# A graph attention block on 8 cores: the output is summed in DRAM by accumulating DMAs, one low part moves from VectorE to GpSimd, and the order of each cycle is changed

## What was changed

Before, GpSimd computed x + hid and then added relu(t) in SBUF, and SyncE stored the sum. Now, for all blocks but the last, SyncE copies x from SBUF to the output, GpSimd issues a DMA that adds hid to the output in DRAM, and later one that adds relu(t). Each of the three waits for the one before it by a semaphore. ScalarE's relu(b, g) waits for the second accumulating DMA of block b-1, and hidden_f32(b) for the first of block b-2. The last block is summed in SBUF as before. The low part of row block 0's probabilities is made on GpSimd. The order in the cycle is changed on TensorE, VectorE, ScalarE and GpSimd.

```diff
 # sync
             for c in range(B + 1):
                 if has(c) and has(c + SLOTS):
-                    sp.wait_ge(xh_done, c + 1)
+                    sp.wait_ge(hid_done, 2 * c + 2)
+                    sp.wait_ge(x_out[c % SLOTS], 16 * (c // SLOTS + 1))
                     sp.dma_start(x_sb[:, c % SLOTS, :], x[c + SLOTS]).then_inc(x_in[c % SLOTS], 16)
                 if has(c + 1):
                     move_q(c + 1)
-                if has(c - 2):
-                    sp.wait_ge(y_done, 2 * (c - 2) + 2)
-                    sp.dma_start(out[c - 2], xhy[:, (c - 2) % SLOTS, :]).then_inc(y_out[(c - 2) % SLOTS], 16)
+                if has(c + 2) and c + 2 < LAST:
+                    copy_x(c + 2)
+            def copy_x(b):
+                sp.wait_ge(x_in[b % SLOTS], 16 * (b // SLOTS + 1))
+                sp.dma_start(out[b], x_sb[:, b % SLOTS, :]).then_inc(x_out[b % SLOTS], 16)
 # tensor
             for c in range(1, B):
                 energies(c, 0)
-                energies(c, 1)
                 if has(c - 2):
                     attend(c - 2, T - 1)
+                energies(c, 1)
                 attend(c - 1, 0)
                 if has(c + 1):
                     project_q(c + 1, 0)
                 energies(c, 2)
+                if has(c - 2):
+                    transform(c - 2, 1)
                 attend(c - 1, 1)
                 energies(c, 3)
-                if has(c - 2):
-                    transform(c - 2, 1)
-                project_u(c, 0)
-                energies(c, 4)
-                attend(c - 1, 2)
-                energies(c, 5)
-                attend(c - 1, 3)
                 if has(c + 1):
                     project_q(c + 1, 1)
+                attend(c - 1, 2)
+                energies(c, 4)
+                attend(c - 1, 3)
+                project_u(c, 0)
+                energies(c, 5)
                 attend(c - 1, 4)
                 energies(c, 6)
+                transform(c - 1, 0)
                 project_u(c, 1)
                 energies(c, 7)
                 attend(c - 1, 5)
-                transform(c - 1, 0)
                 attend(c - 1, 6)
 # vector
                     low_ut(c - 1, 0)
                 row_max(c, 0)
-                row_max(c, 1)
                 if has(c - 2):
                     low_ut(c - 1, 1)
+                    invert_colsum(c - 2, T - 2)
+                row_max(c, 1)
                 if has(c + 2):
                     both_stats(c + 2)
...
-                low_prob(c, 0)
 # scalar
             def hidden_f32(b):
                 act.wait_ge(norm_done, b + 1)
+                if b >= 2:
+                    act.wait_ge(hid_out[b % 2], 16 * (b // 2))
...
             def relu(b, g):
...
-                    act.wait_ge(y_done, 2 * (b - 1) + g + 1)
+                    act.wait_ge(y_out[(b - 1) % SLOTS], 16 * ((b - 1) // SLOTS + 1))
 # gpsimd
             def add_hidden(b):
...
-                pool.tensor_tensor(xhy[:, s, :], x_sb[:, s, :], hid[:, b % 2, :], ALU.add).then_inc(xh_done, 1)
+                if b == LAST:
+                    pool.tensor_tensor(last_y[:, :], x_sb[:, b % SLOTS, :], hid[:, b % 2, :], ALU.add).then_inc(xh_done, 1)
+                else:
+                    pool.wait_ge(x_out[b % SLOTS], 16 * (b // SLOTS + 1))
+                    pool.dma_start(out[b], hid[:, b % 2, :], accum_op=ALU.add).then_inc(hid_out[b % 2], 16)
+            def finish(b):
+                pool.wait_ge(relu_done, 2 * b + 2)
+                pool.wait_ge(hid_out[b % 2], 16 * (b // 2 + 1))
+                pool.dma_start(out[b], act_t[:, :, :], accum_op=ALU.add).then_inc(y_out[b % SLOTS], 16)
...
                 if has(c + 1):
                     low_hidden(c + 1)
                     add_hidden(c + 1)
+                low_prob(c, 0)
                 if has(c - 2):
-                    finish(c - 2, 0)
+                    finish(c - 2)
+                low_prob(c, 1)
                 high_prob(c, 2)
+                low_prob(c, 2)
                 if has(c + 2):
                     layer_norm(c + 2)
-                low_prob(c, 1)
                 scale_u(c, 0)
-                low_prob(c, 2)
                 low_prob(c, 3)
                 low_prob(c, 4)
-                if has(c - 2):
-                    finish(c - 2, 1)
```

More of the change, by code:

```diff
@@ L48, in gnn_block @@
     SPLIT = 5
+    PARTS = 2
     QUARTER = N // 4
@@ L74, in gnn_block @@
         x_sb = sb("x_sb", [P, SLOTS, N])
-        xhy = sb("xhy", [P, SLOTS, N])
+        last_y = sb("last_y", [P, N])
         hid = sb("hid", [P, 2, N])
@@ L159, in gnn_block @@
         x_in = [sem(f"x_in{i}") for i in range(SLOTS)]
+        x_out = [sem(f"x_out{i}") for i in range(SLOTS)]
+        last_out = sem("last_out")
+        hid_out = [sem(f"hid_out{i}") for i in range(2)]
         y_out = [sem(f"y_out{i}") for i in range(SLOTS)]
@@ L202, in gnn_block @@
         pool_hi_done = sem("pool_hi_done")
-        dve_lo_done = sem("dve_lo_done")
         pool_lo_done = sem("pool_lo_done")
@@ L254, in lo_written @@
         def lo_written(b, n):
-            return (pool_lo_done, 4 * (b - 1) + n) if n else (dve_lo_done, b)
+            return pool_lo_done, SPLIT * (b - 1) + n + 1
         def halves(g):
@@ L290, in move_q @@
                                      q_mov[rest * D:(rest + 1) * D, b % 2, halves(g)]).then_inc(q_moved[g], 16)
+            def copy_x(b):
+                sp.wait_ge(x_in[b % SLOTS], 16 * (b // SLOTS + 1))
+                sp.dma_start(out[b], x_sb[:, b % SLOTS, :]).then_inc(x_out[b % SLOTS], 16)
+            copy_x(0)
+            copy_x(1)
             for c in range(B + 1):
                 if has(c) and has(c + SLOTS):
-                    sp.wait_ge(xh_done, c + 1)
+                    sp.wait_ge(hid_done, 2 * c + 2)
+                    sp.wait_ge(x_out[c % SLOTS], 16 * (c // SLOTS + 1))
                     sp.dma_start(x_sb[:, c % SLOTS, :], x[c + SLOTS]).then_inc(x_in[c % SLOTS], 16)
@@ L307, in _ @@
                 if i == 0:
-                    sp.wait_ge(y_done, 2 * LAST + 1)
+                    sp.wait_ge(y_done, 1)
                 else:
                     sp.wait_ge(last_y_done, i)
-                sp.dma_start(out[LAST][:, piece], xhy[:, LAST % SLOTS, piece]).then_inc(y_out[LAST % SLOTS], 16)
+                sp.dma_start(out[LAST][:, piece], last_y[:, piece]).then_inc(last_out, 16)
             for s in range(SLOTS):
-                stores = B // SLOTS + (len(pieces) - 1 if s == LAST % SLOTS else 0)
-                sp.wait_ge(y_out[s], 16 * stores)
+                sp.wait_ge(y_out[s], 16 * (LAST // SLOTS + (s < LAST % SLOTS)))
+            sp.wait_ge(last_out, 16 * len(pieces))
         @block.tensor
@@ L353, in attend @@
                         if m == 0 and n % HB == 0:
-                            pe.wait_ge(ut_hi_done, 2 * (b - 1) + n // HB + 1)
-                            pe.wait_ge(ut_lo_done, 2 * (b - 1) + n // HB + 1)
+                            pe.wait_ge(ut_hi_done, PARTS * (b - 1) + n // HB + 1)
+                            pe.wait_ge(ut_lo_done, PARTS * (b - 1) + n // HB + 1)
                         if m == 0:
@@ L596, in add_c @@
                                          ALU.mult, ALU.add).then_inc(u_raw_done, 1)
-            def low_prob(b, n):
-                dve.wait_ge(*hi_written(b, n))
-                dve.tensor_tensor(prob_lo(b, n), wide[:, n, :], prob_hi(b, n), ALU.subtract).then_inc(dve_lo_done, 1)
             def low_ut(b, g):
                 blocks = split_half(g)
-                dve.wait_ge(ut_hi_done, 2 * (b - 1) + g + 1)
+                dve.wait_ge(ut_hi_done, PARTS * (b - 1) + g + 1)
                 dve.scalar_tensor_tensor(ut_lo[:, b % 2, blocks, :], ut[:, b % 2, blocks, :], 2.0 ** SHIFT,
@@ L720, in _ @@
                 row_max(c, 0)
-                row_max(c, 1)
                 if has(c - 2):
                     low_ut(c - 1, 1)
+                    invert_colsum(c - 2, T - 2)
+                row_max(c, 1)
                 if has(c + 2):
                     both_stats(c + 2)
-                if has(c - 2):
-                    invert_colsum(c - 2, T - 2)
+                row_max(c, 2)
+                row_max(c, 3)
+                invert_colsum(c - 1, 0)
+                if has(c + 1):
+                    split_q(c + 1, 0)
+                row_max(c, 4)
+                invert_colsum(c - 1, 2)
+                if has(c + 1):
+                    split_q(c + 1, 1)
                 if has(c + 2):
                     aggregate(c + 2)
[L730 to L734, removed]
-                add_c(c, 0)
-                row_max(c, 4)
-                invert_rowsum(c, 0)
-                row_max(c, 5)
-                low_prob(c, 0)
-                if has(c + 1):
-                    split_q(c + 1, 1)
-                invert_colsum(c - 1, 2)
+                row_max(c, 5)
+                invert_rowsum(c, 0)
+                add_c(c, 0)
                 row_max(c, 6)
@@ L761, in _ @@
```

(59 more changed lines are left out.)

## The program it belongs to

```python
# per batch block b: x[b] is (C=128, N=1024); wv = wt = adj (128 x 128)
h = jnp.maximum(_layernorm(x, axis=-1), 0.0)
x_q = jnp.einsum('dc,bcn->bnd', wq, h)
x_k = jnp.einsum('dc,bcn->bdn', wq, h)
attn = softmax(jnp.einsum('bnd,bdm->bnm', x_q, x_k), axis=-1)
attn = attn / (1e-9 + attn.sum(axis=1, keepdims=True))
x_v = jnp.einsum('dc,bcn->bdn', wv, h) + bv[None, :, None]
x_r = jnp.einsum('bdn,bnm->bdm', x_v, attn)
t = jnp.einsum('dc,bcn->bdn', wt, h - x_r) + bt[None, :, None]
t = (t - bn_mean) * rsqrt(bn_var + 1e-5) * gamma + beta      # per channel
return x + h + relu(t)
```

## Where the time went without the edit

| what | value |
|---|---|
| time, median of 3 runs (lowest to highest) | 386.38 us (386.29 to 386.47) |
| profiled execution: its time; span of the slowest core | 386.12 us; 384.4 us |
| busy over the span: PE, DVE, ACT, POOL | 92%, 89%, 86%, 85% |
| chain that ended last: PE, DVE, issue | 88%, 5%, 4% |
| PE at L359, idle "issue" before it | 12.7 us in 14 waits |
| DVE low part of row block 0 (L600) | 15 times, mean 1999 ns |
| granted TensorE clock, mean | 0.984 |
| store of one block by SyncE, 512 KB, issue to landing | 4.0 us (median of 15) |

### Its profile

How to read it: one execution, slowest core, us unless ns; L and a number is a source line. 1 busy time by engine, 2 the same in 40 slices (tenths; PEclk the granted TensorE clock), 3 DMA queues, 4 the chain that set the end, 5 groups by cost and what they waited for, 6 DMA issues and landing times.

```text
span 384.3 us, 9299 instructions; the slowest of 8 cores (383.2 to 384.4 us)
## 1 busy us (share of the span) xinstructions
PE 353.5 (92%) x3639; PEld 288.7 (75%) x3639; DVE 343.1 (89%) x692; ACT 329.2 (86%) x578; POOL 325.9 (85%) x255
## 2 busy tenths in 40 slices
PE   7566999989898998989899898989999898999995
PEld 2234888878787787878788787878878787888894
DVE  4987989999999999999999999999999998989811
ACT  3568889989898999989899998989999898979523
POOL 4466898989999998989999898999989899876811
PEclk9966999999999999999999999999999999999999
DMA  6212020040302103030301203030100101010111
GB/s 162 72 55 70 8 64 9 9 116 9 111 12 83 38 27 100 9 109 16 111 9 55 70 9 111 16 111 7 65 9 9 61 9 56 9 65 2 55 56 57
DMA packets 8253, 19.51 MB, mean 51 GB/s; under 512 B 1552, under 2 KB 3984, under 8 KB 8208
## 3 DMA queue, kind: packets, MB, share of 16 engines
q1 hardware_dynamic: 8064, 18.81, 15.9%
q10 hardware_dynamic: 144, 0.09, 0.1%
HBM read 8.54 MB, written 8.39 MB: 44 GB/s over the span
## 4 chain that ended last, share of the span: by engine, by line
PE 88%; DVE 4%; issue 4%; POOL 1%; DMA 1%; ACT 1%; DVEq 0%; POOLq 0%
PE zpsums L363 26%; PE energy L332 14%; PE zpsums L359 10%; PE zpsums L361 9%; PE zpsums L360 9%; PE bank_a L421 4%; PE bank_b L403 2%; PE bank_b L405 2%; PE bank_b L404 2%; PE bank_a L415 2%; PE bank_a L414 2%; PE bank_a L413 2%; DVE energy L554 1%; PE bank_b L383 1%; DMA first_sb<-in_first 1%
## 5 line engine op out<-in xcount | busy, mean ns | idle before, releaser
L554 DVE TENSOR_SCALAR_CACHE_REDUCE energy<-energy,nbeta 128x1024 f32<-128x1024 f32 x126 | 160.8, 1287 | 6.4 <-PE energy L332 5.7
L969 POOL TENSOR_TENSOR prob_pair<-wide,prob_pair 128x1024 bf16<-128x1024 f32 x60 | 141.6, 2378 | 0.0
L359 PE MATMUL zpsums<-ut_hi,prob_pair 128*128 128x129 f16 x595 | 112.9, 221 | 13.2 <-issue 13.0
L361 PE MATMUL zpsums<-ut_hi,prob_pair 128*128 128x129 f16 x595 | 113.0, 220 | 0.0
L360 PE MATMUL zpsums<-ut_lo,prob_pair 128*128 128x129 bf16 x595 | 113.0, 219 | 0.0
L363 PE MATMUL zpsums<-ut,prob 128*128 128x129 f32 x762 | 112.5, 283 | 0.0
L363 PEld LDWEIGHTS zpsums<-ut,prob 128*128 128x128 f32 x762 | 95.4, 192 | 0.0
L781 ACT ACTIVATE wide<-energy,nbias_up 128x1024 f32<-128x1024 f32 x75 | 83.8, 1117 | 8.5 <-DVE nbias_up L559 7.0
L332 PE MATMUL energy<-q_mov,q_sta 128*128 128x512 f16 x252 | 73.7, 385 | 5.8 <-ACT prob L781 4.6
L359 PEld LDWEIGHTS zpsums<-ut_hi,prob_pair 128*128 128x128 f16 x595 | 57.9, 97 | 25.5 <-issue 15.8
L360 PEld LDWEIGHTS zpsums<-ut_lo,prob_pair 128*128 128x128 f16 x595 | 58.5, 98 | 11.1
(11 more groups left out here) (152 smaller groups left out, 613.8 us busy)
## 6 DMA issues: line engine op xcount, KB each, us to landing
x_sb<-in_x SPq DMA_DIRECT2D x15, 512.0 KB, 5.0
out_y<-xhy SPq DMA_DIRECT2D x15, 512.0 KB, 4.0
q_sta<-q_mov SPq DMA_DIRECT2D x60, 32.0 KB, 1.8
x_sb<-in_x SPq DMA_DIRECT2D x2, 256.0 KB, 3.6
out_y<-xhy SPq DMA_DIRECT2D x1, 256.0 KB, 3.0
out_y<-xhy SPq DMA_DIRECT2D x2, 128.0 KB, 2.0
first_sb<-in_first ACTq DMA_DIRECT2D x1, 84.0 KB, 3.7
more_sb<-in_more SPq DMA_DIRECT2D x1, 64.0 KB, 1.8
```

Of the source, the lines that this page charges most:

```text
L359: pe.matmul(z, hi, ut_hi[:, b % 2, n, :], start=(n == first), stop=False)
L361: mm = pe.matmul(z, lo, ut_hi[:, b % 2, n, :], start=False, stop=(n == last))
L554: lowest = dve.tensor_scalar(e_block(b, k)[:, :], e_block(b, k)[:, :], nbeta[:, :], None, ALU.mult, ALU.min, accum_out=nbias[:, k:k + 1])
L969: pool.tensor_tensor(prob_lo(b, n), wide[:, n, :], prob_hi(b, n), ALU.subtract).then_inc(pool_lo_done, 1)
```

## Expected

TensorE's 21.06 us a period was taken as the floor: ending 14 stops gives back at most 12.7 us, to 373.7 us. Taking three quarters of that gave 377 us, range 372 to 386.

## On the chip

The kernel now needs 3.5% less time.

The changed kernel takes 373.3 us (median of 4 runs, 371.01 to 374.18), against 386.43 us for the kernel before on the same chip: a ratio of 0.9651, 95% interval 0.9608 to 0.9694. That is 13.1 us or 3.5% less. The profiled execution took 373.24 us, with a span of 371.5 us on the slowest core and 367.8 us on the fastest.

The account below looks back on a forecast made before the run.

Parts of the forecast that it names:

- The row minimum taken out from ahead of the operand ends the stop: Steady middle: moving VectorE's 1.28 us row minimum of row block 1 behind ut's second low half mostly ends TensorE's 0.99 us stop.
- TensorE's work of about 21.06 us is the floor: Steady middle: once its 0.99 us stop goes, TensorE's 21.06 us bounds the 22.05 us period from below.
- ScalarE and GpSimd will keep a quarter of the gain: Steady middle: little spare time on both engines, and the later relu, leave three quarters of at most 12.7 us.
- The estimate for the two DMA issues: GpSimd, each period: issuing two accumulating DMAs, which no profile row priced, costs an estimated 1 us each.
- GpSimd's load: GpSimd, each period: loses 2.37 and twice 1.27 us, gains 2.38 us and two issues, staying at about 20.7 us.
- 14 stops, 12.7 us at most: Whole steady part: removing 14 TensorE stops gives back at most 12.7 us, to 373.7 us.
- Head and tail stay within 1 us: Start and end of the kernel: change within 1 us, the extra 512 KB store a block hidden behind compute.
- the stated floor of 373.7 us: Whole kernel: the time if 14 stops give back the full 12.7 us.
- The strongest way to the other side: Late DMAs or 2 us issues stop TensorE an extra half microsecond in 15 periods: about 394 us; slower had chance 0.16.

## Looking back

### Why the prediction was right, and where it was not

The forecast was 377 us, faster, in a range of 372 to 386; 373.3 us was measured, against 386.4 before.

**The main cause.** The period of a block fell from 22.05 to 20.92 us because TensorE's only stop in it, 0.99 us for the second low half of ut, is gone, and with it 0.13 us of the product behind it. From cycle 2 to cycle 14, with twelve such stops, that is 13.6 us. It needed all of the change. These are the combinations that ran:

| order | sums of y | low part of row block 0 | ratio to before | period, us |
|---|---|---|---|---|
| old | SBUF | VectorE | 1 | 22.05 |
| new | SBUF | VectorE | 0.9818 | 21.45 |
| new | DMA | VectorE | 0.9832 | 21.40 |
| new | SBUF | GpSimd | 1.0039 | 22.24 |
| old | DMA | GpSimd | 0.9983 | 21.99 |
| new | DMA | GpSimd | 0.9651 | 20.92 |

The new order gives about half. The other half comes with the low part taken off VectorE, and GpSimd can take that part only because the DMAs took the sums from it: with the sums left in SBUF GpSimd itself set a period of 22.24 us. In the new order the DMAs without the moved low part bring nothing, and the two reliefs without the order next to nothing. The old order with one relief alone did not run.

**"The row minimum taken out from ahead of the operand ends the stop": half right.** The place is necessary: with the operand put back behind that row minimum in the changed kernel the stop was 0.99 us again and the ratio 1.0024. It isn't sufficient: the operand alone moved ahead of the row minimum in the kernel before made it slower, 1.0099, with a period of 22.38 us whose chain runs through VectorE and ScalarE; the row minimum that went behind came 0.94 us too late for ScalarE. The prediction read the stop as a single late operand. Close behind it stood a second ring, between VectorE and ScalarE, and the new order also had to keep that one short. In the kernel after ScalarE makes the high part of row block 0 ahead of the softmax of row block 1 and goes from one to the other without a wait; that this step is what does it was not tried by itself.

Nor is a full VectorE needed for the stop: with the operand put back in the changed kernel VectorE was busy for only 18.5 of 22 us, and TensorE stopped for the same 0.99 us.

**"TensorE's work of about 21.06 us is the floor": right.** The chain of the kernel after lies on TensorE without a stop, at 20.92 us a period. The 0.14 us below the forecast is the product behind the stop, 0.09 us in place of 0.22.

**"ScalarE and GpSimd will keep a quarter of the gain": wrong.** In the steady part they keep none of it. The estimate for the two DMA issues was good, 1 us each against 0.94 and 0.86 us measured. GpSimd's load was not: the forecast said about 20.7 us a period, though its own terms (20.78 less 4.91, plus 2.38 and 2) give 20.25, and 19.0 of 20.92 us was measured. The Trainium skill, "DMA: Bandwidth & Descriptors", "SWDGE vs HWDGE vs iDMA", says that an accumulate during a DMA has to be issued from GpSimd, whose core makes the descriptors; the trace agrees in that these two issues take up GpSimd's own time. ScalarE was busy for 21.44 us of 22, and that was enough; fullness by itself was no evidence that it would stop TensorE.

**"14 stops, 12.7 us at most": mis-sized.** The sum of the waits was right, but each of the twelve full stops also had its 0.13 us in the product behind it, so the steady part gave back 13.6 us, more than the stated ceiling.

**"Head and tail stay within 1 us": wrong for the head.** Up to cycle 2 the slowest core after is 2.8 us later than the slowest before. Behind cycle 14 it is 2.0 us shorter, of which 0.7 us are the last two, short stops; what gave the rest is open. The chain of the slowest core after names what the head lost, the parts of q on their way to q_sta before the first cycle:

```profile
29.97 4.77 DMA q_sta<-q_mov
```

Cores 3, 6 and 7 have that piece, of 4.77, 5.75 and 4.83 us, and are the longest (371.5, 371.0, 370.2 us); the other five have none and take 367.8 to 369.0 us. From 30 to 40 us the DMA share is 0.72 to 0.83, against 0.18 to 0.24 before, and core 3's granted clock there averages 0.51, near the lower level of 1.2 GHz, after TensorE had stood still; on core 0, which had no such wait, it is 0.66. The piece appears in all four kernels with the sums by DMA and on no core of the four without.

The traces also tell which of the added transfers delays q: GpSimd's accumulating DMA of block 1. Its issue on core 3, then on core 0:

```profile
29.50 0.95 POOL L958 DMA_DIRECT2D out_y<-hid  x1 [0.21 <-issue]
...
27.82 0.95 POOL L958 DMA_DIRECT2D out_y<-hid  x1 [0.21 <-issue]
```

On core 3 SyncE issued the second of the four moves of q at 29.97 us, behind it, and that move took 4.77 us. On core 0 SyncE issued it at 27.78 us, just ahead, and it took 1.88 us. On all 32 cores of the four kernels every move issued 0.24 us or more behind that DMA took 3.1 to 6.8 us, and every one issued earlier at most 1.95 us. No copy of x was in flight when the second move went out: the first two had landed by 18.2 us, and the third goes out behind all four moves. So a race of some tenths of a microsecond decides which cores lose time in the head. Whether a plain DMA of 512 KB in that place would delay q as much did not run.

**How much of the hit was luck.** The mechanism in the steady part was the one forecast. But 373.3 us lies so near the stated floor of 373.7 us because the steady part and the tail gave more than was forecast and the head took 2.8 us back. One of the four executions, in which no core took longer than 369.2 us, ran in 371.01 us, below the stated range.

**The strongest way to the other side: did not happen.** It was that the accumulating DMAs land late or are dear to issue. They do land later, 6.1 and 5.5 us against 3.1 us for a plain store. But in the steady part nothing waits for them: the second one of a block went out at 211.80 us and had landed at 217.67 us, and the next relu that needs it ran at 220.78 us, 3.1 us later. An issue costs GpSimd under 1 us, not 2. Where a late landing did cost time was in the head, through the moves of q.

### What to carry to other kernels

A short stop on the busiest engine's chain can hide a second chain that is just as long. Move the operand, but then ask what that makes late, and order or relieve that too: here the moved operand alone cost 1%, relieving VectorE and GpSimd alone gave nothing, the whole new order alone gave 1.8%, and all together 3.5%.

Offloading an addition to an accumulating DMA is worth only what the freed engine can then take over. Here the DMAs saved GpSimd 3 us a period and nothing in time, until a 2.1 us operation moved there from VectorE; look at the start of the kernel too, where one large accumulating DMA, issued just ahead of small, urgent moves, made them take 3 to 7 us in place of 1.9.

### What the runs showed of the hardware

Small VectorE operations on SBUF can take as long as the GpSimd operation that runs beside them. The scaling of 128 x 3 elements took 0.24 us at the least in these traces. Its median was 1.13 us before, 0.60 us after, and 2.01 us with both reliefs in the old order, where it met a run of three GpSimd low parts and ended within 0.05 us of that run. The first low half of ut (128 x 516) took 0.66 us or, beside GpSimd, 1.63 us before and 2.49 us with the sums left in SBUF and the low part moved. It goes the other way too: GpSimd's scaling of 128 x 1 elements took 0.27 us, and 1.31 us beside VectorE's low part. So VectorE's 21.18 busy microseconds in 22 were not all work, and the order decides which operations meet. The Trainium skill, "SBUF — State Buffer", "Who interferes with whom", has this as a rule: VectorE in some forms and GpSimd share a pair of SBUF ports, and the one that comes second waits until the other's instruction is over. The end times here agree; the time that the lock alone costs was not measured apart.
